# Node steps of a five-layer graph network: PE's product earlier and DVE's use of it later, POOL's second power operation in the next turn

## What was changed

Four things are done. In layers 0 and 1 PE's transposes and product of the node step come one and two tiles earlier (transposes after tile 8, product after tile 10), and DVE takes the product at `j == 15` and not 13. In layers 3 and 4 the transposes come after tile 2, the product after tile 4, and DVE's steps from the product on move by two tiles. In layer 2 POOL's second power step of a block (`var2`, `std2`) leaves the end of the turn for the next turn, behind the gather of tile 5. Tiles that belong to no block now name the last block and not the first, and DVE waits for its own adds of the turn before ahead of the node step.

```diff
-                def turn(c):
+                def turn(c, second=False):
                     for j in range(BODY):
...
                         pool.indirect_dma_start(out=G[:, s, 0:width], out_offset=None, in_=table,
                                                 in_offset=bass.IndirectOffsetOnAxis(ap=r[:, column:column + 1], axis=0))\
                             .then_inc(gathered[s], 16)
+                        if second and j == 5:
+                            deviation(c - (NODE + 1), 0, "var2", "std2", (c - NODE) * 2 - 1)
 
                 if L == 2:
                     with pool.Fori(0, NODE) as c:
                         turn(c)
-                    with pool.Fori(NODE, TURNS) as c:
-                        turn(c)
+                    turn(NODE)
+                    deviation(0, 0, "var", "std", 0)
+                    with pool.Fori(NODE + 1, TURNS) as c:
+                        turn(c, second=True)
                         deviation(c - NODE, 0, "var", "std", (c - NODE) * 2)
-                        deviation(c - NODE, 0, "var2", "std2", (c - NODE) * 2 + 1)
                     i = TURNS - NODE
+                    deviation(i - 1, 0, "var2", "std2", 2 * i - 1)
                     deviation(i, 0, "var", "std", 2 * i)
...
-                    ch.step(V.tensor_tensor(of_, in_, lane[:, u], ALU.mult))
+                    ch.step(V.scalar_tensor_tensor(out=of_, in0=lane[:, u], scalar=-float(LASTB), in1=in_,
+                                                   op0=ALU.add, op1=ALU.mult))
...
+                ch.step(V.tensor_scalar(tbf[:, k, :], tbf[:, k, :], float(LASTB), None, ALU.add))
+                ch.wait()
...
                         if with_node:
+                            if j == 1:
+                                dve.wait_ge(done[L], c * BODY + BODY)
                             node(L, j, c - NODE, 0, None)
...
                 load_node(HALF[L])
+                dve.wait_ge(done[L], TILES + BODY)
...
-                if j == 13:
+                if j == 15:
                     dve.wait_ge(S["mm"], i + 2)
                     dve.wait_ge(S["sto"], prev * 16 + 16)
                     V.tensor_tensor(st[:, par, 0:width], ps[4 + par][:, 0:width], bias, ALU.add).then_inc(S["st"], 1)
...
-                if j == 7:
+                if j == 9:
                     dve.wait_ge(S["mm"], i + 2)
                     ch.step(V.tensor_tensor(h, ps[4 + par][:, 0:D], bias, ALU.add))
-                if j == 8:
+                if j == 10:
                     ch.wait()
                     dve.sem_inc(S["st"], 1)
                     statistics(par, h)
-                if j == 9:
+                if j == 11:
                     ch.wait()
                     moments(par, S["var"])
-                if j == 10:
+                if j == 12:
                     ch.step(scaled(par, t, h, g))
-                if j == 11:
+                if j == 13:
                     inverse(par, S["std"], i)
                     ch.wait()
-                if j == 12:
+                if j == 13:
                     shifted(par, t, t, be).then_inc(S["ts"], 1)
-                if j == 14:
+                if j == 15:
                     dve.wait_ge(S["sg"], i + 1)
...
                 if L == 4:
-                    if j == 15:
+                    if j == 16:
                         dve.wait_ge(x3_in[par], 16 if par else i * 16 + 16)
...
-                        if with_node and j == early_ + 3:
+                        if with_node and j == early_ + 2:
                             product(c - NODE, 0)
...
-            edge_sums(0, D, wl1, D, 9)
+            edge_sums(0, D, wl1, D, 8)
             pe.wait_ge(s_ld["last"], 16 * 4)
-            edge_sums(1, AW, wpg, 2 * D, 9)
+            edge_sums(1, AW, wpg, 2 * D, 8)
...
-                edge_sums(L, D, wab[:, L - 3], D, 3)
+                edge_sums(L, D, wab[:, L - 3], D, 2)
```

## The computation

```python
# layer 0
msg = all_msg[rel_type, src] * norm * sigmoid(all_gate[rel_type, src])
x = layernorm(x + relu(segment_sum(msg, dst)))
# layer 1
h = x @ W.T + b
x = layernorm(x + segment_sum(h[col], row))
# layer 2
ei = concatenate([x[src], edge_attr])
msg = sigmoid(ei @ Wg + bg) * (relu(ei @ W1 + b1) @ W2 + b2)
out = segment_sum(msg, dst) + x
x = layernorm(x + layernorm(out) * gamma + beta)
# layers 3 and 4, each
agg = segment_sum(x[col], row) / deg
h = layernorm((x + agg) @ W.T + b) * g + beta
x = silu(h)
# at the end: x = layernorm(x_before_layer_3 + x)
```

## The kernel as it stood

| what | number |
|---|---|
| time, median of 3 runs (lowest, highest) | 7945.98 us (7940.73, 7949.71) |
| profiled execution, its time and its span | 7938.73 us, 7937.0 us |
| busy: PE, DVE, ACT, POOL | 66%, 54%, 22%, 64% |
| granted TensorE clock, share of full | 0.82 |
| POOL idle before gathers of layers 0, 1, 2, 3, 4 (832 each) | 324.5, 350.8, 675.9, 296.5, 354.6 us |
| one turn of layer 2 (from one second power step to the next) | 4653.15 to 4691.61 us |
| the two operations of that power step on POOL | 0.67 and 0.60 us |
| DVE's waits in layer 2: gate sum for PE, adds for PE, message for ACT | 128.9, 57.1, 46.8 us |

### One profiled run, no edit

One profiled execution on the slowest core, in us unless ns is written; L12 is line 12 of the kernel. 1 busy time (PEld: TensorE's weight loads), 2 busy tenths in 40 slices (PEclk: granted clock), 3 DMA queues, 4 the chain that ended last, 5 costly groups with the idle time before them and its releaser, 6 DMA issues.

```text
span 7937.0 us, 126593 instructions
## 1 busy us (share of the span) xinstructions
PE 5261.3 (66%) x22602; PEld 3674.3 (46%) x22602; DVE 4314.0 (54%) x11911; ACT 1761.1 (22%) x3253; POOL 5040.0 (64%) x5181
## 2 busy tenths in 40 slices
PE   6999456665000666666999999999766666565565
PEld 3444234343000333334988888888533333333333
DVE  8600356565000455554777777777655555566665
ACT  3455011111000000000333333333111111132332
POOL 0577677777777667665444444445577777677775
PEclk9999688777555788877999999999877777777777
DMA  6454344444000333335544545545433434433434
GB/s 176 140 160 149 76 109 108 109 109 95 3 3 3 104 110 112 108 107 108 141 129 131 135 128 134 136 128 140 102 108 106 110 108 105 96 111 110 112 111 91
DMA packets 806728, 865.03 MB, mean 109 GB/s; under 512 B 582365, under 2 KB 627251, under 8 KB 794021
## 3 DMA queue, kind: packets, MB, share of 16 engines
q0 software_dynamic: 251904, 656.71, 31.5%
q1 hardware_dynamic: 498374, 60.19, 5.3%
q10 hardware_dynamic: 56412, 147.72, 5.0%
HBM read 713.27 MB, written 148.72 MB: 109 GB/s over the span
## 4 chain that ended last, share of the span: by engine, by line
PE 34%; issue 18%; POOL 13%; DVE 12%; DMA 11%; DVEq 11%; SPq 1%; POOLq 0%; ACT 0%; ACTq 0%
PE ps L1347 16%; POOL r_src L426 11%; DVEq L748 9%; PE ps L1429 5%; DVE acc L781 4%; PE ps L1440 3%; PE ps L1365 3%; DMA arena<-t_rel,rec 2%; DMA arena<-t_pg,rec 2%; DVE onehot L774 2%; DMA arena<-t_h,rec 2%; DMA arena<-t_x,rec 2%; PE ps L1406 2%; DMA arena<-t_y,rec 2%; POOL arena L450 1%
## 5 line engine op out<-in xcount | busy, mean ns | idle before, releaser
L1347 PE MATMUL ps<-arena,onehot 128*128 128x256 f32 (+1 forms) x4992 | 1897.7, 506 | 1915.0 <-DVE onehot L774 967.1
L1347 PEld LDWEIGHTS ps<-arena,onehot 128*128 128x128 f32 x4992 | 1083.7, 244 | 2673.0 <-issue 2040.6
L781 DVE TENSOR_TENSOR acc<-acc,ps 128x256 f32 (+1 forms) x3328 | 1394.4, 419 | 650.4 <-PE ps L1347 562.4
L774 DVE TENSOR_SCALAR onehot<-lane,rec 128x128 f32<-128x128 f32 x2496 | 715.8, 301 | 1188.9 <-DMA rec<-r_src 610.9
L426 POOL DMA_INDIRECT r_src<-scat x800 | 949.3, 1187 | 512.6 <-issue 508.9
L450 POOL DMA_INDIRECT arena<-t_pg,rec x832 | 803.7, 966 | 675.9 <-DMA rec<-r_dst 254.3
L450 POOL DMA_INDIRECT arena<-t_y,rec x832 | 795.5, 956 | 354.6 <-issue 196.7
L450 POOL DMA_INDIRECT arena<-t_h,rec x832 | 791.1, 951 | 350.8 <-DVE acc L781 181.0
L450 POOL DMA_INDIRECT arena<-t_rel,rec x832 | 789.2, 949 | 324.5 <-issue 192.3
L450 POOL DMA_INDIRECT arena<-t_x,rec x832 | 793.5, 954 | 296.5 <-issue 177.7
L1347 PE MATMUL ps<-arena,early 128*128 128x256 f32 x1664 | 619.3, 502 | 506.7 <-DVE early L771 298.5
(11 more groups left out here) (183 smaller groups left out, 8323.4 us busy)
## 6 DMA issues: line engine op xcount, KB each, us to landing
t_rel<-arena ACTq DMA_DIRECT2D x98, 1024.0 KB, 4.1
rec<-r_dst SPq DMA_DIRECT2D x1664, 3.0 KB
early<-in_edge_attr SPq DMA_DIRECT2D x832, 32.0 KB
arena<-t_rel,rec POOLq DMA_INDIRECT x832
arena<-t_h,rec POOLq DMA_INDIRECT x832
arena<-t_pg,rec POOLq DMA_INDIRECT x832
arena<-t_x,rec POOLq DMA_INDIRECT x832
arena<-t_y,rec POOLq DMA_INDIRECT x832
```

The lines of the kernel that those rows point to most:

```text
L774: V.tensor_scalar(onehot[:, s, :], lane[:, :], node, None, ALU.is_equal).then_inc(hot[L], 1)
L781: V.tensor_tensor(a, a, bank[:, 0:width], ALU.add).then_inc(done[L], 1)
L1347: T_.matmul(ps[j % 4][:, 0:width], rows_of, G[:, j % U, 0:width], start=True, stop=True).then_inc(summed[L], 1)
```

## On the chip

New time over old: 1.0037, so close to no change.

The changed kernel took 7976.45 us (median of 7 runs, 7966.6 to 7985.5), the kernel before 7945.98 us (7 runs, 7940.73 to 7955.33): a ratio of 1.0037, 95% interval 1.0026 to 1.0048. It is slower, by about 30 us. The two profiled executions differ a little more, 7982.3 against 7937.0 us of span.

What follows compares the result with a forecast made beforehand. POOL was taken to set the pace in layers 0, 1, 3 and 4, DVE in layer 2. Credits of 70 us (layers 0, 1) and 10 us (layers 3, 4), with layer 2 even, gave 7,870 us, between 7,790 and 7,965.

Steps and rivals of the forecast that it cites:

- The forecast of that wait: Layer 2, DVE's last node operation: result some 8.4 us after 4690.69, wanted at 4695.15, a new wait of about 4 to 5 us.
- the case that the 4.5 us were read from: Record fetch in the trace before the change: the add ends at 4710.57, the gather starts at 4715.11, 4.5 us.
- DVE loses about 5 us in the first pairs ... that loss goes: Layer 2: POOL sits out DVE's second variance, next rows come late; moving the power step removes DVE's 5 us loss.
- layer 2 as even, within 1 us a turn: Layer 2: the 5 us loss that goes against a new wait of about 4 to 5 us, even within 1 us a turn.
- the layer DVE's alone: Layer 2: DVE was taken to set the pace, at 38.45 us a turn.
- 70 us were credited to layers 0 and 1: Layers 0 and 1: POOL loses 75 and 101 us idle, part at a layer's start; DVE ends turns 2 us earlier, 70 us credited.
- 10 us to layers 3 and 4: Layers 3 and 4: the turn's end waits for gathered rows, not for the product, so only 10 us credited.
- The reason given: Layers 0, 1, 3, 4: POOL sets the pace, 16 gathers fill 20.0 us a turn, hiding most of DVE's product wait.
- The strongest way to the other side: Record fetch takes 6 us, layer 2 loses 1.5 us in 47 turns, others give 20 us: about 7,995 us; slower 0.18.

## Afterwards

### Why the prediction was wrong

The forecast was 7,870 us, faster; the kernel took 7976.45 us, 0.37% slower.

- **The main cause: DVE waits in layer 2 for a power step that now stands behind a record fetch.** POOL's second power operation was moved behind the gather of the next turn's sixth tile (tile 5). The records of tiles 4 to 7 are fetched together, and only after DVE has added the last pair of the four tiles that held their places a turn earlier. In the turn shown the gather of tile 4 started 6.3 us after that add; two gathers and the power step follow. DVE needs the result 4.6 us after the add and over the layer it waited 224.9 us for it in 47 turns, 4.8 us each. Layer 2 grew from 1892.4 to 1994.3 us. With the power step put back at the end of its own turn, all else as changed, layer 2 took 1888.0 us and the kernel 0.9915 of the time before; with the step behind tile 3, ahead of that fetch, the wait was 2.0 us, layer 2 took 1759.4 us and the kernel 0.9748.

- **The forecast of that wait held, in part by luck.** It named a new wait of 4 to 5 us a turn, out of a fetch of 4.5 us, two gathers of 2.5 us and two operations of 1.3 us. These make 8.3 us (8.4 were written), and with DVE due 4.5 us after the add they give a wait of 3.8 us. Measured were 4.8 us. In the turn shown the fetch took 6.3 us and not 4.5, and the gathers with the operations 3.1 us and not 3.8; the two errors went against each other. SP's four issues took 1.90 us in both cases, but the waiting gather started 4.2 us after the last of them, against 2.4 us in the case that the 4.5 us were read from. A fetch of 6.2 us stood in the trace of before, one turn ahead of that case: the add below ends at 4660.48 us, the gather that waits for the records starts at 4666.67 us, and POOL had run gather after gather until 1.6 us before it.

```profile
4660.06 0.42 DVE L1001 TENSOR_TENSOR acc<-acc,ps 128x256 f32 x1
...
4666.67 0.94 POOL L450 DMA_INDIRECT arena<-t_pg,rec  x1 [1.58 <-DMA rec<-r_dst]
```

The slow fetches shown come with four or more gathers issued just before, the fast one with two. Whether the gathers delay the records was not tried.

- **The step that failed: "DVE loses about 5 us in the first pairs ... that loss goes", and from it "layer 2 as even, within 1 us a turn".** The forecast took it that POOL, no longer standing for DVE's second variance, would gather the next turn's rows early enough for DVE to lose nothing there. The gain is real, but it is 2.7 us a turn and not 5. DVE's waits in layer 2 for PE's two products, for ACT and for its own adds, first before and then after:

```profile
DVE early L981 <- PE ps L1415: 128.9, 110, 6.8
...
DVE acc L1001 <- PE ps L1440: 55.2, 149, 0.9
...
DVE st L991 <- ACT early L1232: 46.8, 114, 1.0
...
DVE acc L1001 <- DVE acc L1001: 18.9, 94, 0.5
```

```profile
DVE early L991 <- PE ps L1425: 52.5, 55, 6.9
...
DVE acc L1011 <- PE ps L1450: 39.8, 99, 0.9
DVE st L1001 <- ACT early L1242: 24.0, 57, 0.4
...
DVE acc L1011 <- DVE acc L1011: 6.3, 42, 0.2
```

They add up to 249.8 us before and 122.6 us after: 127 us went, 2.7 us in each of 47 turns. Against the new wait of 4.8 us that leaves a loss of 2.1 us a turn, and the layer lost 101.9 us, 2.2 us a turn. Where the new wait was absent, with the step behind tile 3, the earlier gathers were worth 1888.0 - 1759.4 = 128.6 us against the step put back in its own turn, again 2.7 us a turn. The forecast called the layer DVE's alone and priced its idle time as if it could all go. Five us in each of 47 turns would have brought the 1888.0 us down to 1653 us, but with the step behind tile 3 PE alone was busy for 1711.8 of 1761 us, at a granted clock of 1.00. So PE needs nearly the whole turn; that the rest of DVE's idle time was time in which PE still worked is read from these sums and was not tried by itself.

- **PE's clock made it worse.** While DVE waits, PE runs dry and stands, 2.92 us in the turn shown. Soon after it restarts, its 128x256 matmuls take 0.41 us and not 0.28 for about 3 us, and the granted clock is 0.50 from 4660.80 to 4663.00 us, the lower of its two levels (1.2 and 2.4 GHz). The granted clock of layer 2 was 0.98 before, 0.95 after, and 1.00 with the step behind tile 3. The Trainium skill's page "TensorE: Matmul & The Clock Gate", section "What's actually happening", says that the clock is either half or full and follows how busy PE has been; the trace agrees on the two levels, with granted clocks of 0.50 and 1.00 and the 0.41 and 0.28 us. The same matmuls kept PE busy for 59 us more after than before, out of the 103 us by which the layer's stretch grew; the other 44 us are idle time of PE. PE's busy time times the granted clock is 1711 us before, 1714 us after and 1712 us with the step behind tile 3, the same within the rounding of the clock, so by these sums the 59 us are the clock's. The kernel before had slow stretches too, one of them behind 2.17 us of waiting for gathered rows; the change did not bring them in, they took more of the layer. With the step one gather earlier, behind tile 4, DVE's wait and PE's idle time fell by 62.5 us each, PE's busy time by 53.5 us and the layer by 116.5 us. A run that changes the clock alone was not made.

- **The other layers: right in direction, a little too high.** 70 us were credited to layers 0 and 1 and 10 us to layers 3 and 4. Measured were 56.8 us in layer 1, 1.5 us in layer 0 and 3.8 us in layers 3 and 4. With the order of layers 0 and 1 changed alone, layer 1 took 1074.8 us and not 1132.1. In layers 3 and 4 the runs differ: with the step behind tile 3 they took 2195.2 us together, and 2207.8 us in the kernel that changes layers 0 and 1 alone, timed beside it; that is 12.6 us, near the 10. The reason given, that POOL's gathers hide most of DVE's wait for the product, held: of 501.0 us of such waits 483.5 us went, and the four layers became only 62.1 us shorter, while DVE's waits for the tiles' own products rose by 414.5 us. In layer 1 POOL's idle time for DVE's adds fell from 181.0 to 90.3 us. Why layer 0, where 145.6 us of the product's wait went, gained nothing stays open: there POOL's idle time for DVE's adds was 130.7 us before and 126.5 us after.

- **The strongest way to the other side came close, in part for its own reason.** It had a record fetch of 6 us and a layer 2 that loses 1.5 us a turn; these measured 6.3 us and 2.2 us. The longer fetch is behind the 1.0 us by which the wait passed the 3.8 us that the forecast's terms give. The larger part of the loss, 2.3 us a turn, comes from the 2.7 us that were won back in place of 5, which it did not have.

### What to carry to other kernels

When an operation that another engine waits for moves behind other work in an in-order queue, list everything that this queue waits for ahead of the new place, and trace each back to its own release, in more than one turn: here two tiles further meant one fetch that was released 4.6 us before the result was due and took 6.3 us, and the same move two tiles earlier turned a loss of 0.4% into a gain of 2.5%. Before the idle time of one engine is counted as a gain, see how much of it is another engine's working time: here the gain that was counted would have taken the layer below PE's 1711.8 us.

### What was not expected of the hardware

A wait of 2 to 3 us on PE could cost more than itself. After idle stretches of 2.92, 2.17 and 2.10 us (the changed kernel, the one before, the one with the step behind tile 4) PE ran for some 3 us with 0.41 us for a matmul that takes 0.28 us at a granted clock of 1.00:

```profile
4548.81 0.67 PE L1434 MATMUL ps<-b2h,ones_r 128*128 128x512 f32 x1 [2.10 <-DVE HTl L983]
4549.28 0.41 PE L1439 MATMUL ps<-w2h,HTh 128*128 128x256 f32 x1
...
4551.62 0.41 PE L1439 MATMUL ps<-w2h,HTl 128*128 128x256 f32 x1
...
4555.15 0.29 PE L1439 MATMUL ps<-w2l,HTh 128*128 128x256 f32 x1
```

This is the timeline of PE in the kernel with the step behind tile 4: the same form of matmul is at 0.41 us right after the wait and at 0.29 us four microseconds later. Not every such wait was followed by a slow stretch. One turn earlier in the same kernel PE stood for 2.04 us and the matmuls behind it took 0.28 and 0.29 us:

```profile
4512.03 0.50 PE L1434 MATMUL ps<-b2h,ones_r 128*128 128x512 f32 x1 [2.04 <-DVE HTl L983]
4512.37 0.29 PE L1439 MATMUL ps<-w2h,HTh 128*128 128x256 f32 x1
4512.49 0.28 PE L1439 MATMUL ps<-w2l,HTh 128*128 128x256 f32 x1
```

What decides between the two cases is not shown here.

The fetch of a few small records is long beside the engines' work: from the add that releases it to the gather that uses it 6.3 us passed in the turn shown of the changed kernel, for four loads of 3.0 KB each, of which SP's four issues are 1.90 us.
